# The bias of V: from a matmul per projection tile to additions on the residual rows

### What is the reference?

```python
query, key, value = x @ Wq.T + bq, x @ Wk.T + bk, x @ Wv.T + bv
a = jnp.where(mask, query @ key.T * scale, 0.0)
scores = (a + b + edge_encoding) * jnp.where(mask, 1.0, -1000000.0)
softmax = jax.nn.softmax(scores, axis=-1) * mask
return softmax @ value
...
x = x + _L1_gnn_ref(h, adj, adj, ...)
```

### What was edited?

The bias row is loaded to all 128 partitions, and the fast path (taken for these inputs) has no bias matmul; the first matmul of the product with the weights starts the accumulation. VectorE makes each row's in-mask share `zz / z` (one more small multiply per call of `row_coefs`) and adds `bv` times the share to the residual rows, ahead of the operation that reads O: four additions in each of chunks 1 to 4, one in each of the sixteen tiles of the upper stage.

```diff
-                sp.wait_ge(bv_zero, 1)
-                sp.dma_start(bvrow[0:BK, 0:D], bv.rearrange("(a d) -> a d", a=1).partition_broadcast(BK))\
+                sp.dma_start(bvrow[:, 0:D], bv.rearrange("(a d) -> a d", a=1).partition_broadcast(P))\
...
-            pool.memset(bvrow[:, :], 0.0).then_inc(bv_zero, 1)
+            pool.memset(bvrow[:, D:DV], 0.0).then_inc(bv_zero, 1)
...
+                act.wait_ge(bv_zero, 1)
                 act.activation(bvr[:, :], bvrow[:, :], ACT.Copy).then_inc(w_hi, 1)
...
                 dve.reciprocal(coef[:, cols], coef[:, cols]).then_inc(link, 1)
                 dve.wait_ge(link, l_n)
+                dve.tensor_tensor(zz[:, 0, cols], coef[:, cols], zz[:, 0, cols], ALU.mult)
                 dve.tensor_tensor(coef[:, cols], coef[:, cols], ee[:, 0, cols], ALU.mult).then_inc(done, 1)
...
                         for b in range(CT):
                             t = CT * (c - 1) + b
+                            xo = x1[(c - 1) % 3][:, b, :]
+                            dve.scalar_tensor_tensor(out=xo, in0=bvrow[:, 0:D], scalar=zz[:, 0, t:t + 1], in1=xo,
+                                                     op0=ALU.mult, op1=ALU.add).then_inc(biased, 1)
+                        for b in range(CT):
+                            t = CT * (c - 1) + b
                             n = ring[("O", c - 1, b // 2)]
+                            dve.wait_ge(biased, t + 1)
                             dve.wait_ge(ring_full, n + 1)
...
                 dve.wait_ge(x1t_loaded[p % 2], 16 * (p // 2 + 1))
+                dve.scalar_tensor_tensor(out=x1t[p % 2][:, :], in0=bvrow[:, 0:D], scalar=zz[:, 0, col(t)],
+                                         in1=x1t[p % 2][:, :], op0=ALU.mult, op1=ALU.add).then_inc(biased, 1)
+                dve.wait_ge(biased, HT + p + 1)
                 dve.wait_ge(o_full, p + 1)
...
-                        pe.matmul(o, pick[:, :], bvr[:, :], start=True, stop=False)
+                        if not fast:
+                            pe.matmul(o, pick[:, :], bvr[:, :], start=True, stop=False)
                         for kk in range(KD):
                             last = mm3(pe, o, KTh[:, kk, w], KTl[:, kk, w], Vwh[:, kk, :], Vwl[:, kk, :],
-                                       False, kk == KD - 1)
+                                       fast and kk == 0, kk == KD - 1)
```

More of the change, by code:

```diff
@@ L317, in gnn_kernel @@
         coef_done = sem("coef_done")
+        biased = sem("biased")
         spilled = sem("spilled")
```

### What does the profiler show before the change?

One profiled execution on the slowest core, in us unless ns is written; L12 is line 12 of the kernel. 1 busy time (PEld: TensorE's weight loads), 2 busy tenths in 40 slices (PEclk: granted clock), 3 DMA queues, 4 the chain that ended last, 5 costly groups with the idle time before them and its releaser, 6 DMA issues.

```text
span 714.8 us, 10078 instructions
## 1 busy us (share of the span) xinstructions
PE 672.6 (94%) x3733; PEld 577.7 (81%) x3733; DVE 585.0 (82%) x967; ACT 437.6 (61%) x492; POOL 273.9 (38%) x380
## 2 busy tenths in 40 slices
PE   1889799999999999999999999999899999999996
PEld 0667588788888888888888889988788988889886
DVE  5999997999999999899996588886676676676673
ACT  4768778866896877878611455664545445554452
POOL 5547572666556547575342555530000000000000
PEclk9999899999999999999999999999999999999999
DMA  8999998999999999999811122443655565555510
GB/s 330 422 426 414 410 424 346 401 403 350 419 421 384 420 408 385 404 421 346 276 48 45 32 81 86 148 145 103 236 186 168 177 207 173 171 188 189 171 53 18
DMA packets 43150, 186.48 MB, mean 261 GB/s; under 512 B 3895, under 2 KB 23512, under 8 KB 27608
## 3 DMA queue, kind: packets, MB, share of 16 engines
q1 hardware_dynamic: 43096, 185.78, 68.3%
HBM read 179.47 MB, written 6.29 MB: 260 GB/s over the span
## 4 chain that ended last, share of the span: by engine, by line
PE 75%; DVE 13%; issue 4%; DMA 3%; POOL 2%; ACT 1%; SPq 0%; DVEq 0%; POOLq 0%; ACTq 0%
PE ps L420 24%; PE ps L421 23%; PE ps L422 23%; PE ps L1709 4%; DVE alo L1040 3%; DMA row<-in_adj_dram 2%; DVE aggT L1125 1%; DVE mn L1096 1%; DVE aggT L1127 1%; POOL xc L726 1%; DVE mnb L1101 1%; DVE Wlo L1143 1%; DMA offr<-in_adj_dram 1%; DMA xc<-in_x_dram 1%; PE ps L1593 1%
## 5 line engine op out<-in xcount | busy, mean ns | idle before, releaser
L420 PE MATMUL ps<-ahi,Ghi 128*128 128x512 f32 x512 | 203.3, 397 | 25.1 <-POOL Glo L686 14.2
L421 PE MATMUL ps<-alo,Ghi 128*128 128x512 f32 x512 | 202.3, 395 | 0.0
L422 PE MATMUL ps<-ahi,Glo 128*128 128x512 f32 x512 | 202.2, 395 | 0.0
L1040 DVE TENSOR_TENSOR alo<-raw,ahi 128x2048 fp32r<-128x2048 f32 (+1 forms) x65 | 162.2, 2524 | 5.5 <-ACT ahi L827 3.5
L420 PEld LDWEIGHTS ps<-ahi,Ghi 128*128 128x128 f32 x512 | 98.0, 191 | 48.0 <-POOL Glo L686 14.3
L812 ACT ACTIVATE row<-row 128x4096 f32<-128x4096 f32 (+1 forms) x32 | 112.4, 3514 | 7.9 <-DMA row<-in_adj_dram 7.8
L422 PEld LDWEIGHTS ps<-ahi,Glo 128*128 128x128 f32 x512 | 98.0, 191 | 20.8
L421 PEld LDWEIGHTS ps<-alo,Ghi 128*128 128x128 f32 x512 | 98.0, 191 | 20.3
L694 POOL CAST ahi<-raw 128x2048 fp32r<-128x2048 f32 x32 | 70.0, 2189 | 53.6 <-PE ps L422 47.5
L827 ACT ACTIVATE ahi<-raw 128x2048 fp32r<-128x2048 f32 (+1 forms) x33 | 61.3, 1860 | 31.9 <-PE ps L422 28.1
L420 PE MATMUL ps<-Vh,PTh 128*128 128x256 f32 x256 | 74.4, 291 | 3.2 <-DVE PTl L1384 3.2
(11 more groups left out here) (164 smaller groups left out, 1301.0 us busy)
## 6 DMA issues: line engine op xcount, KB each, us to landing
row<-in_adj_dram SPq DMA_DIRECT2D x30, 2048.0 KB, 11.4
raw<-in_adjT_dram SPq DMA_DIRECT2D x56, 1024.0 KB, 8.8
adjr<-in_adj_dram SPq DMA_DIRECT2D x16, 1024.0 KB, 5.3
offr<-in_adj_dram SPq DMA_DIRECT2D x15, 1024.0 KB, 5.1
raw<-in_adjT_dram SPq DMA_DIRECT2D x16, 512.0 KB, 7.1
xg<-in_x_dram SPq DMA_DIRECT2D x16, 256.0 KB, 7.5
row<-in_adj_dram SPq DMA_DIRECT2D x4, 1024.0 KB, 10.8
xc<-in_x_dram SPq DMA_DIRECT2D x8, 512.0 KB, 3.9
```

What stands on the lines that cost most here:

```text
L420: e.matmul(o, lh, rh, start=first, stop=False)
L421: e.matmul(o, lh, rl, start=False, stop=False)
L422: return e.matmul(o, ll, rh, start=False, stop=last)
L1040: dve.tensor_tensor(alo[w % RAWS][:, part], raw[w % RAWS][:, part], ahi[w % RING_A][:, part].bitcast(F32), ALU.subtract).then_inc(lo_dve, 1)
```

### How long did it take before?

| | |
|---|---|
| time, median of 3 | 718.34 us (718.32 to 718.62) |
| profiled execution | 716.72 us |
| its span | 714.8 us |
| TensorE busy | 672.6 us (94%) |
| VectorE busy | 585.0 us (82%) |
| ScalarE / GpSimd busy | 437.6 / 273.9 us |
| bias matmuls of V | 32, from 403.6 to 501.9 us, 281 ns each as recorded |

### What did the forecast say?

In the projection stage TensorE runs almost without gaps, VectorE just behind; VectorE's additions would make TensorE wait. Chunks 1 to 3 cost 3.7 us, chunk 4 1.86: 5.5 more, 0.5 given back, hence 723.4 us, range 720.0 to 727.0.

### Did it help?

Run time went up by 4.7%.

The changed kernel took 752.67 us, median of 6 runs (750.07 to 753.74), beside 718.48 us before (6 runs). The ratio is 1.0466, 95% interval 1.0446 to 1.0486: about 34 us slower. The profiled execution took 750.07 us.

What follows compares the result with a forecast made beforehand.

Steps and rivals of the forecast that it cites:

- The direction: Whole kernel: slower by over 0.2% given 0.82, within 0.2% 0.10, faster by over 0.2% 0.08.
- the price of the additions: VectorE, chunks 1 to 4: four 256-column operations at 0.415 us each, 1.86 us per chunk with the small product.
- a price per element: Dearer case: at Alo's 2.20 us for 1024, one addition takes 0.55 us and the sum is near 7.5 us.
- TensorE would wait at the third V tile: Chunks 1 to 4: additions delay the evictions of O that free its bank, beyond a slack of 0.4 us.
- the distance of the S scores: Projection stage: S scores come 1.2 us later per chunk, 3.7 us over chunks 1 to 3.
- The small product: VectorE, one in each of chunks 1 to 4, counted at 0.2 us.
- my sum: Chunks 1 to 4 together: 5.5 us more, before 0.5 us given back for matmuls saved elsewhere.
- What I gave back: Matmuls saved elsewhere: only 0.5 us, in chunk 7; the others stand ahead of waits that grow instead.
- the 1.86 us I had counted: Chunk 4: Alo follows the evictions and TensorE already waited 0.76 us for it, so all 1.86 us count.
- the additions of the upper stage cost nothing: Upper stage: they fall into the 1.23 us VectorE waits for TensorE before a tile's last operation.

### Why was the prediction wrong?

The cause, shown: the four bias additions of a chunk read both wide inputs from SBUF, and while one of GpSimd's operations that read SBUF runs beside them they do not advance. They took 6.74 us in chunk 2 (6.76 and 6.75 us in chunks 1 and 3). The same instructions took 1.67 us with GpSimd made to wait until they were done, and four such operations took 1.66 us beside a running GpSimd with one input read from PSUM; so changed, the kernel took 722.23 and 721.48 us instead of 752.67 us. The Trainium skill states in SBUF — State Buffer, section Who interferes with whom: "A DVE instruction with two SBUF inputs contends with a GpSimd instruction that reads SBUF" (DVE is VectorE). In the section Summary: rules for kernel authors of the same page, the Trainium skill adds that the second one to issue is blocked until the first has finished. The trace agrees: the first addition started 0.08 us after GpSimd's operation, took 2.58 us, and ended 0.28 us after that operation had ended.

Point by point:

- Forecast: 723.4 us, 720.0 to 727.0; measured: 752.67 us. The direction held, the size did not.
- The step that failed is the price of the additions. I had taken 1.66 / 4 = 0.415 us each from the evictions of O (VectorE's reading of O into the residual rows), which have the same width but read one input from PSUM. The evictions kept that price beside GpSimd: in chunk 3 of the kernel before they and GpSimd's split of the aggregate both started at 449.36 us. The additions, with both inputs in SBUF, have it only while GpSimd is quiet; beside it the four took 6.74 us instead of 1.66 us. The trace before had a warning, in these rows of GpSimd and VectorE:

```profile
464.13 2.42 POOL L726 TENSOR_TENSOR xc<-xc,b0row 128x1024 f32<-128x1024 f32 x1 [0.82 <-DMA xc<-in_x_dram]
...
476.66 1.22 DVE L1353 TENSOR_TENSOR Alo<-aggT,Ahi 128x1024 fp32r<-128x1024 f32 x1 [0.19 <-ACT Ahi L845]
...
476.80 1.15 POOL L716 TENSOR_TENSOR hs<-hs,pw 128x4 f32<-128x4 f32 x1
```

  VectorE's own split of the aggregate in chunk 4, both inputs in SBUF, took 2.20 us, from 465.43 us; GpSimd's addition to xc ran from 464.13 to 466.55 us. The like split one chunk later began at 476.66 us, ahead of a small operation of GpSimd at 476.80 us, and took 1.22 us; this time GpSimd's operation was the one held up, 1.15 us where its like takes 0.20 us. I had seen the 2.20 us, and turned them into a price per element (0.55 us for one addition). They were 1.1 us of standing still until GpSimd's operation ended, and then the split.
- That TensorE would wait at the third V tile of each chunk for the evictions of O was right: 22.8 us, in four waits of 3.5 to 6.5 us. With one input of the additions read from PSUM, where they cost what I had taken, the distance of the S scores of chunks 2 and 3 was 457.84 - 442.07 = 15.77 us, beside 14.55 us before: 1.22 us more, and I had 1.2. The distances from chunk 0 to 1 and from 1 to 2 grew by 0.98 and 1.00 us. The small product was a little too dear in my sum: the next operation started 0.08 us after it (443.22 and 443.30 us), and I had counted 0.2 us.
- What I gave back was too small: 0.5 us from the matmuls outside chunks 1 to 4, and nothing in chunk 4. The removal without the additions of chunks 1 to 4 gained 3.3 us. With one input read from PSUM the split Alo of chunk 4 started only after GpSimd's xc and took 1.22 us in place of 2.20 us, so chunk 4 lost less than the 1.86 us I had counted. So the whole came to +2.8 us there (721.48 beside 718.69) where I had 5.0: even with the additions at my price, my sum was 2.2 us too high.
- The second step that was missing: the clock. I had no term for it, since TensorE's longest wait in this stage before was 1.4 us and the clock 1.00. With waits of 6.2 to 6.5 us in chunks 1 to 3 it fell to 0.50, and the matmuls after them started 0.22 us apart. With TensorE kept busy through these waits, by extra matmuls whose results nothing reads, the clock stayed at 1.00 and the kernel took 739.15 us, 13.5 us less. The Trainium skill, TensorE: Matmul & The Clock Gate, Part 1, section What's actually happening, says that the clock depends on how busy the array has been recently; the windows of chunk 2 agree, with 1.00 from 444 to 448 us, where the wait began, and 0.50 from 452 to 460 us, behind it.
- That the additions of the upper stage cost nothing was right: 192.5 us beside 192.7 us from the first tile's final operation to the last tile's. GpSimd does almost nothing there (6.3 us of 100), the addition took 0.49 us, and VectorE's waits for TensorE before the sixteen final operations fell from 21.4 to 10.2 us in all.

The sum of the runs: the removed matmuls, without the additions of chunks 1 to 4, 715.42 - 718.69 = -3.3 us; the additions' own time, with one input from PSUM and so not blocked, 721.48 - 715.42 = +6.1 us; the blocking itself, with TensorE kept busy in its waits, 739.15 - 721.48 = +17.7 us; and the clock that it brought down 752.67 - 739.15 = +13.5 us; together 34.0 us. The border between the last two is only as good as the four runs with the extra matmuls, which spread over 5.9 us. The recorded lengths of the additions agree with it: 6.76, 6.74, 6.75 and 3.79 us in place of four times 1.66 us are 17.4 us more.

### What carries over to other kernels?

Before work is moved to VectorE, look at where its wide inputs lie and what GpSimd does at that moment. A price from a row with one input in PSUM does not hold for the same operation with both in SBUF beside GpSimd: about 0.42 us became 2.58 us. And where such an operation of the old kernel shows two durations, ask the timeline of GpSimd before taking the longer as a rate. A wait on TensorE can cost more than its length: here 17.7 us of blocking brought a further loss of about 13.5 us at the lower clock with it.

### What did the hardware show that was not expected?

GpSimd's operations were lengthened only a little (xc 2.52 us in place of 2.40 us, adjd 1.33 us in place of about 1.18 us), while VectorE's were held up by a factor of four over the group: operations that follow each other closely on GpSimd let one addition through between two of them. So the blocking went with the number and length of GpSimd's operations, while VectorE's own work stayed the same: in chunk 4, where GpSimd had only xc (2.50 us), the four additions took 3.79 us.

How long the clock stayed low also differed. Behind the wait of chunk 1 the matmuls were at full pace after some 4 us (from 428.73 to about 432.5 us), behind that of chunk 2, of about the same length, after some 12 us (451.07 to 463.1 us), behind that of chunk 3 after some 10 us (477.42 to about 487 us). In chunk 4 the clock was still 1.00 from 498 to 500 us, past the wait of 3.51 us that ended at 499.64 us, and 0.50 from 502 to 504 us, with TensorE busy again. The five other runs of the changed kernel had a mean granted clock of 0.958 to 0.961 in place of the profiled run's 0.966, and took 1.5 to 3.7 us longer. What made these differences was not tried, and stays open.
